# Hidden maxima taken from magnitudes one butterfly level earlier, the last level scaled, and rounding in one pass

### What is the reference?

```python
def act_quant(x):                      # one step size for each row
    scale = 127.0 / clip(max(abs(x), axis=-1, keepdims=True), EPS)
    return clip(round(x * scale), -128.0, 127.0) / scale

def h_bitlinear(x, w):
    return act_quant(fwht(x)) @ weight_quant(w).T

# hidden_states (256 rows of a core, 512), w_gate and w_up (2048, 512), w_down (512, 2048)
gate = h_bitlinear(hidden_states, w_gate)
up = h_bitlinear(hidden_states, w_up)
return h_bitlinear(silu(gate) * up, w_down)   # fwht, maximum and rounding of 2048-wide rows
```

### Which lines change?

For each row tile, ScalarE takes the magnitudes of the values below the last butterfly level. One VectorE instruction adds the magnitudes of each pair and takes the maximum, which is that of the last level's output, as max(|a+b|, |a-b|) = |a| + |b|. The step size is thus known before the last level, which multiplies its sums and differences by the inverse step size as it writes them. Rounding is then one pass (add and take away the shift constant): three of the four half row tiles on GpSimd, one on VectorE; before, ScalarE and VectorE did it in two passes. The 128-wide Hadamard products alternate between banks 7 and 1. The last level, magnitudes and maximum of the first row tile come in the sixth step, before the eighth product; before, the last level came there and the maximum after the eighth product. The second half of the second row tile is turned and multiplied before the first half.

```diff
+        if x == 6:
+            absolute(0, 1024, 1024, 4)
         y = x - 1
         if 0 <= y < NX:
             w.wait_ge(S_["utr"], y + 1)
             w.wait_ge(S_["uhad"], y - 1)
             e.activation(K.ut[:, y % 2, :], K.PS[6][:], ACT.Copy).then_inc(S_["ut"], 1)
+        if x == 5:
+            absolute(0, 0, 1024, 2)
+        if x == NX + 1:
+            absolute(1, 0, 1024, 6)
...
+    def absolute(t, first, n, told):
+        w.wait_ge(S_["lev"], told)
...
+        c = slice(first, first + n)
+        e.activation(K.u[:, 0, c], below(K, t)[:, c], ACT.Abs).then_inc(S_["abs"], 1)
...
+    def top(t):
+
+        z, so_far = K.u[:, 0, :], 0.0
+        parts = ((0, 1024, 2),) if t == 0 else ((512, 512, 4), (0, 512, 5))
+        for first, n, told in parts:
+            to = K.tops[:, 0:1] if first else K.sc[0][:, t, 7:8]
+            w.wait_ge(S_["abs"], told)
+            w.wait_ge(dc.sem, dc.n)
+            dc.inc(e.tensor_tensor_reduce(z[:, first:first + n], z[:, first:first + n], z[:, 1024 + first:1024 + first + n], 1.0, so_far, ALU.add, ALU.max, to))
+            so_far = to
+        step_size(e, w, dc, K, 0, t, 4, EPS / C11, "ams")
+
     def across(t):
-        butterfly(e, w, dc, K, t, 3, 0, HID)
...
+        a, b, inv = below(K, t), hidden(K, t), K.sc[0][:, t, 5:6]
+        w.wait_ge(S_["lev"], 4 * t + 4)
+        for h, op in ((1, ALU.subtract), (0, ALU.add)):
+            c, rest = slice(1024 * h, 1024 * h + 1024), K.tops[:, 1 + h:2 + h]
+            e.tensor_tensor_reduce(b[:, c], a[:, 0:1024], a[:, 1024:2048], inv, 0.0, op, ALU.max, rest).then_inc(S_["cross"], 1)
 
     for x in range(NX + 2):
         if x < NX:
             gate_up_vector(e, w, K, 0, x)
         if x == 6:
+            top(0)
             across(0)
-        if x == 7:
-            top(0)
+            w.wait_ge(S_["cross"], 2)
...
+def whole_crossed(e, w, K, t, h):
+
+    S_, c = K.S, slice(1024 * h, 1024 * h + 1024)
+    w.wait_ge(S_["cross"], 2 * t + 2 - h)
+    e.tensor_scalar(K.ub[:, t, c], hidden(K, t)[:, c], MAGIC, -MAGIC, ALU.add, ALU.add).then_inc(S_[f"ub{t}{h}"], 1)
...
+def feed0_out(K, x):
+    return K.PS[(7, 1)[x % 2]]
```

More of the change, by code:

```diff
@@ L682, in gate_up_tensor, with place @@
         m.then_inc(S_[f"{told}{o}"], 1)
+def place(o, t, h):
+    return 2 * t + (1 - h if (o, t) == (0, 1) else h)
 def half_bank(K, h):
@@ L693, in back @@
     w.wait_ge(S_[f"xqt{o}"], NT)
-    if o == 0 and h:
+    if o == 0:
         w.wait_ge(S_["uev"], NX)
@@ L699, in back, with down @@
     m.then_inc(S_[f"ubt{o}"], 1)
-def down(e, w, K, o, t, chunks=range(16)):
+def down(e, w, K, o, t, steps=range(16)):
     S_ = K.S
-    for c in chunks:
-        if c % 8 == 0:
-            w.wait_ge(S_[f"uqt{o}"], 2 * t + c // 8 + 1)
+    for i in steps:
+        c = (i + 8) % 16 if (o, t) == (0, 1) else i
+        if i % 8 == 0:
+            w.wait_ge(S_[f"uqt{o}"], 2 * t + i // 8 + 1)
             w.wait_ge(S_[f"tern{o}"], PIECES)
             w.wait_ge(S_[f"th{o}"], NX - 1)
-        m = e.matmul(K.PS[1 + t][:], K.uqt[:, t, c, :], K.wb[8 + c // 4][:, 512 * (c % 4):512 * (c % 4) + 512], start=c == 0, stop=c == 15)
-    if c == 15:
+            if o == 0:
+                w.wait_ge(S_["uev"], NX)
+        m = e.matmul(K.PS[1 + t][:], K.uqt[:, t, c, :], K.wb[8 + c // 4][:, 512 * (c % 4):512 * (c % 4) + 512], start=i == 0, stop=i == 15)
+    if i == 15:
         m.then_inc(S_[f"down{o}"], 1)
@@ L728, in silu, with hidden, below, whole_scalar @@
     e.activation(K.th[:, k2, :], K.PS[2 + 2 * k2][:], ACT.Silu, scale=K.sc[o][:, t, 2:3]).then_inc(S_[f"th{o}"], 1)
-def hidden(K, o, t):
-    return K.v[:] if o == 0 and t == 1 else K.u[:, t, :]
-def shift_scalar(e, w, K, o, t, h):
-    S_, c = K.S, slice(1024 * h, 1024 * h + 1024)
[L739 to L746, removed]
+def hidden(K, t):
+    return K.v[:] if t == 1 else K.u[:, t, :]
+def below(K, t):
+    return K.u[:, t, :] if t == 1 else K.v[:]
+def whole_scalar(e, w, K, t, h):
+    S_, c = K.S, slice(1024 * h, 1024 * h + 1024)
+    w.wait_ge(S_[f"um{t}"], h + 1)
     e.activation(K.ub[:, t, c], K.u[:, t, c], ACT.Identity, bias=K.nmagic[:]).then_inc(S_[f"ub{t}{h}"], 1)
@@ L752, in columns @@
     S_ = K.S
-    w.wait_ge(S_[f"ubt{o}"], 2 * t + h + 1)
+    w.wait_ge(S_[f"ubt{o}"], place(o, t, h) + 1)
     e.activation(K.uqt[:, t, 8 * h:8 * h + 8, :], half_bank(K, h).rearrange("p (j n) -> p j n", n=128), ACT.Copy).then_inc(S_[f"uqt{o}"], 1)
@@ L796, in quantise, with shift_vector, whole_vector @@
     e.tensor_scalar(K.xb[:, t, :], K.xq[:, t, :], -MAGIC, None, ALU.add).then_inc(S_[f"xb{o}"], 1)
-def shift_vector(e, w, K, o, t, h):
+def shift_vector(e, w, K, t, h):
     S_, c = K.S, slice(1024 * h, 1024 * h + 1024)
-    e.tensor_scalar(K.u[:, t, c], hidden(K, o, t)[:, c], K.sc[o][:, t, 5:6], MAGIC, ALU.mult, ALU.add).then_inc(S_[f"um{t}{h}"], 1)
-def whole_vector(e, w, K, o, t, h):
+    e.tensor_scalar(K.u[:, t, c], K.u[:, t, c], K.sc[1][:, t, 5:6], MAGIC, ALU.mult, ALU.add).then_inc(S_[f"um{t}"], 1)
+def whole_vector(e, w, K, t, h):
     S_, c = K.S, slice(1024 * h, 1024 * h + 1024)
-    w.wait_ge(S_[f"um{t}{h}"], o + 1)
+    w.wait_ge(S_[f"um{t}"], h + 1)
     e.tensor_scalar(K.ub[:, t, c], K.u[:, t, c], -MAGIC, None, ALU.add).then_inc(S_[f"ub{t}{h}"], 1)
+def whole_crossed(e, w, K, t, h):
+    S_, c = K.S, slice(1024 * h, 1024 * h + 1024)
+    w.wait_ge(S_["cross"], 2 * t + 2 - h)
+    e.tensor_scalar(K.ub[:, t, c], hidden(K, t)[:, c], MAGIC, -MAGIC, ALU.add, ALU.add).then_inc(S_[f"ub{t}{h}"], 1)
 def weight_factors(e, w, K, o):
@@ L900, in feed0_hadamard @@
     w.wait_ge(S_["ut"], x + 1)
-    w.wait_ge(S_["uev"], x)
+    w.wait_ge(S_["uev"], x - 1)
     w.wait_ge(S_["had2"], 4)
@@ L906, in feed0_hadamard @@
         if x < 4:
-            m = e.matmul(K.PS[7][:, c], ut[:, c], K.had, start=True, stop=True)
+            m = e.matmul(feed0_out(K, x)[:, c], ut[:, c], K.had, start=True, stop=True)
         else:
-            m = e.matmul(K.PS[7][:, 256 * (j // 2):256 * (j // 2) + 256], ut[:, c], K.had2[:, j % 2, :], start=j % 2 == 0, stop=j % 2 == 1)
+            m = e.matmul(feed0_out(K, x)[:, 256 * (j // 2):256 * (j // 2) + 256], ut[:, c], K.had2[:, j % 2, :], start=j % 2 == 0, stop=j % 2 == 1)
     m.then_inc(S_["uhad"], 1)
@@ L932, in feed0_tensor @@
     back(e, w, K, 0, 0, 0)
-    keep_warm(e, K, 14, 6)
     back(e, w, K, 0, 0, 1)
+    keep_warm(e, K, 8, 6)
+    down(e, w, K, 0, 0, range(0, 8))
+    keep_warm(e, K, 8, 6)
+    down(e, w, K, 0, 0, range(8, 16))
+    keep_warm(e, K, 12, 6)
+    back(e, w, K, 0, 1, 1)
     keep_warm(e, K, 4, 6)
-    down(e, w, K, 0, 0)
-    keep_warm(e, K, 10, 6)
     back(e, w, K, 0, 1, 0)
-    back(e, w, K, 0, 1, 1)
+    keep_warm(e, K, 4, 6)
     down(e, w, K, 0, 1)
@@ L950, in feed0_scalar @@
     codes(e, w, K, 0, 0)
+    def absolute(t, first, n, told):
+        w.wait_ge(S_["lev"], told)
+        if t:
+            w.wait_ge(S_["ub00"], 1)
+            w.wait_ge(S_["ub01"], 1)
+        c = slice(first, first + n)
+        e.activation(K.u[:, 0, c], below(K, t)[:, c], ACT.Abs).then_inc(S_["abs"], 1)
     for x in range(NX + 2):
@@ L960, in feed0_scalar @@
             e.activation(K.ut[:, y % 2, :], K.PS[6][:], ACT.Copy).then_inc(S_["ut"], 1)
+        if x == 5:
+            absolute(0, 0, 1024, 2)
+        if x == NX + 1:
+            absolute(1, 0, 1024, 6)
         y = x - 2
-        if y == NX - 1:
-            shift_scalar(e, w, K, 0, 0, 0)
-            whole_scalar(e, w, K, 0, 0, 0)
         if 0 <= y < NX:
@@ L967, in feed0_scalar @@
             w.wait_ge(S_["utr"], y + 1)
[L968 to L973, removed]
+            e.activation(K.u[:, y // 4, 512 * (y % 4):512 * (y % 4) + 512], feed0_out(K, y)[:], ACT.Copy).then_inc(S_["uev"], 1)
+    columns(e, w, K, 0, 0, 0)
+    absolute(1, 1536, 512, 7)
+    absolute(1, 1024, 512, 8)
+    columns(e, w, K, 0, 0, 1)
     magnitude(e, w, K, 1, 0)
-    for h in range(2):
+    for h in (1, 0):
         columns(e, w, K, 0, 1, h)
@@ L985, in butterfly, with butterfly_told @@
     dc.inc(e.tensor_tensor(b[:, :, 0], a[:, :, 0], a[:, :, 1], ALU.add))
+def butterfly_told(e, w, dc, K, t, first):
+    a, b = (z[:, first:first + 1024].rearrange("p (two d) -> p two d", two=2) for z in ((K.u[:, 0, :], K.v[:]) if t == 0 else (K.v[:], K.u[:, 1, :])))
+    w.wait_ge(dc.sem, dc.n)
+    e.tensor_tensor(b[:, 1], a[:, 0], a[:, 1], ALU.subtract).then_inc(K.S["lev"], 1)
+    e.tensor_tensor(b[:, 0], a[:, 0], a[:, 1], ALU.add).then_inc(K.S["lev"], 1)
 def feed0_vector(e, w, dc, K):
@@ L1006, in feed0_vector @@
         quantise(e, w, dc, K, 0, t, K.PS[(1, 6)[t]][:])
-    def across(t):
-        butterfly(e, w, dc, K, t, 3, 0, HID)
-    def top(t):
-        w.wait_ge(dc.sem, dc.n)
-        largest(e, w, dc, K, 0, t, 4, hidden(K, 0, t), EPS / C11, "ams")
+    def top(t):
[4 more added lines that the diff above has]
+            w.wait_ge(S_["abs"], told)
+            w.wait_ge(dc.sem, dc.n)
```

(25 more changed lines are left out.)

### What does the profiler show before the change?

The page is one execution under the profiler, slowest core; times in us unless marked ns, Lnnn a source line. Parts: engine busy times, 40 slices in busy tenths (PEclk is TensorE's granted clock), DMA queues, the critical chain, the costliest instruction groups (busy, mean ns, idle before and its releaser), DMA issues.

```text
span 359.2 us, 4967 instructions; the slowest of 8 cores (354.7 to 359.2 us)
## 1 busy us (share of the span) xinstructions
PE 268.6 (75%) x1562; PEld 212.8 (59%) x1562; DVE 287.8 (80%) x844; ACT 243.4 (68%) x387; POOL 142.3 (40%) x131
## 2 busy tenths in 40 slices
PE   6402201008899899874889999999999998999986
PEld 5101101007666686662668989898989897778443
DVE  4999999999948997652687888788878888659892
ACT  3479999998166477661566666666677765686672
POOL 1014994710100001151234447677766665451440
PEclk9855555556999999997899999999999999999999
DMA  8999995000000299995957627364554443000001
GB/s 183 322 338 311 338 322 175 0 2 0 2 0 2 55 274 327 328 327 118 315 127 262 173 99 174 122 158 165 139 183 119 146 120 88 1 2 0 2 0 58
DMA packets 12153, 52.75 MB, mean 147 GB/s; under 512 B 1632, under 2 KB 2144, under 8 KB 9056
## 3 DMA queue, kind: packets, MB, share of 16 engines
q1 hardware_dynamic: 11840, 52.30, 48.3%
q10 hardware_dynamic: 288, 0.14, 0.2%
HBM read 45.63 MB, written 0.52 MB: 128 GB/s over the span
## 4 chain that ended last, share of the span: by engine, by line
PE 46%; DVE 26%; DMA 12%; issue 8%; ACT 6%; SPq 1%; DVEq 0%; ACTq 0%
DVE marks L529 9%; DMA kk<-kk 4%; PE ps L1106 4%; PE ps L1098 4%; PE ps L681 4%; DMA wf<-in_wff 4%; PE ps L1131 3%; PE ps L710 2%; PE ps L1145 2%; DMA ra<-in_wa 2%; PE ps L1124 2%; PE ps L1125 2%; PE ps L1139 2%; PE ps L1140 2%; PE ps L1176 2%
## 5 line engine op out<-in xcount | busy, mean ns | idle before, releaser
L380 POOL TENSOR_SCALAR wf<-wf,winv 128x2048 f32<-128x2048 f32 x24 | 48.4, 2025 | 47.6 <-DVE e L1359 31.3
L529 DVE TENSOR_SCALAR_CACHE_REDUCE marks<-level,mid 128x512 bf16<-128x512 f32 x75 | 55.5, 741 | 0.7
L387 ACT ACTIVATE wb<-wf,nmagic 128x2048 bf16<-128x2048 f32 x24 | 47.5, 1993 | 0.0
L340 ACT ACTIVATE junk<-wf 128x2048 bf16<-128x2048 f32 x24 | 45.6, 1901 | 0.3 <-DMA wf<-in_wff 0.3
L395 PE MATMUL ps<-onesf 128*128 128x128 f32 x202 | 28.2, 302 | 19.9 <-DVE cc L591 18.8
L395 PEld LDWEIGHTS ps<-onesf 128*128 128x128 f32 x202 | 27.2, 216 | 20.7 <-DVE cc L591 18.9
L357 PE MATMUL ps<-wsum,onesf 128*128 128x1 f32 x24 | 5.6, 355 | 45.3 <-ACT junk L340 45.3
L1463 POOL TENSOR_TENSOR r<-r,r 128x768 f32<-128x768 f32 x16 | 29.3, 1833 | 15.6 <-DVE r L1385 15.6
L1453 POOL TENSOR_TENSOR wql<-ra,wqh 128x512 fp32r<-128x512 f32 x16 | 20.6, 1286 | 33.1 <-ACT wqh L1281 33.1
L1348 DVE TENSOR_REDUCE nm<-ps 128x1 f32<-128x512 f32 x32 | 20.7, 686 | 15.2 <-PE ps L1125 15.1
L357 PEld LDWEIGHTS ps<-wsum,onesf 128*128 128x128 f32 x24 | 5.3, 328 | 46.3 <-ACT junk L340 46.3
(11 more groups left out here) (259 smaller groups left out, 761.6 us busy)
## 6 DMA issues: line engine op xcount, KB each, us to landing
wf<-in_wff SPq DMA_DIRECT2D x24, 1024.0 KB, 20.1
ra<-in_wa SPq DMA_DIRECT2D x16, 512.0 KB, 5.0
rb<-in_wb SPq DMA_DIRECT2D x16, 512.0 KB, 4.9
kk<-kk SPq DMA_DIRECT2D x24, 256.0 KB, 5.3
tabs<-in_tabs SPq DMA_DIRECT2D x1, 768.0 KB, 25.6
X<-in_x SPq DMA_DIRECT2D x1, 512.0 KB, 7.2
ktab<-in_kvtabT SPq DMA_DIRECT2D x1, 512.0 KB, 28.3
kvtab<-in_kvtab SPq DMA_DIRECT2D x1, 512.0 KB, 27.9
```

The costliest lines, as they stand in the source:

```text
L340: e.activation(K.junk[:], K.wf[i][:], ACT.Abs, accum_out=K.wsum[o][:, i:i + 1]).then_inc(S_[f"mag{o}"], 1)
L380: e.tensor_scalar(K.wf[i][:], K.wf[i][:], K.winv[o][:, m:m + 1], MAGIC, ALU.mult, ALU.add).then_inc(S_[f"wround{o}"], 1)
L387: e.activation(K.wb[i][:], K.wf[i][:], ACT.Sign, bias=K.nmagic[:]).then_inc(S_[f"tern{o}"], 1)
L529: dc.inc(e.tensor_scalar(K.marks[:, t, :], K.level[:, t, :], K.mid[:, t:t + 1], None, ALU.is_lt, ALU.add, accum_out=K.cnt[:, t:t + 1]))
```

### What were the times without the change?

| | |
|---|---|
| time, median of 2 runs | 359.84 us (359.83 to 359.85) |
| time of the profiled execution | 360.97 us |
| its span on the slowest core | 359.2 us |
| TensorE matmuls busy | 268.6 us (75%) |
| VectorE busy | 287.8 us (80%) |
| ScalarE busy | 243.4 us (68%) |
| GpSimd busy | 142.3 us (40%) |
| DMA, mean over the span | 147 GB/s |

### What happened to the run time?

Run time went up by 1.0%.

| | before | after |
|---|---|---|
| time, median | 360.38 us (10 runs) | 363.76 us (11 runs) |
| ratio to before | 1 | 1.0103, 95% interval 1.0088 to 1.0117 |
| profiled span, slowest core | 359.2 us | 362.1 us |
| VectorE / ScalarE / GpSimd busy | 287.8 / 243.4 / 142.3 us | 286.4 / 241.4 / 156.8 us |

What follows compares the result with a forecast made beforehand. The stage was taken to end as late as the eighth gated product starts the next stage's loads; 0.9 + 0.6 + 1.2 + 0.6 = 3.3 us ahead of it gave 359.8 + 3.3 = 363.1 us, range 359.8 to 366.0 us.

Steps and rivals of the forecast that it cites:

- The loads set the end: End of the feed-forward stage: as late as the eighth gated product, at 122.37 us before, starts the next stage's loads.
- the later eviction: VectorE before the eighth product: ScalarE's half-tile magnitudes precede the eviction awaited at 115.03 us, adding some 0.9 us.
- waiting for magnitudes: Sixth step: the second half of the magnitudes lasts beyond the seventh product, so VectorE waits 0.6 us.
- the pair sums with their maximum: VectorE before the eighth product: adding pairs and taking their maximum over 1024 columns costs about 1.22 us.
- the step size: VectorE before the eighth product: working out the step size adds about 0.6 us.
- The last level's two passes: VectorE before the eighth product: the last butterfly level stays two passes of 1.2 us, adding nothing to the sum.
- Nothing counted for the tail: Work after the eighth product: the maximum, rounding pass and bank wait taken out there count for none of the time.
- the step that took the tail to be shorter after the change: After the last product: a tail shorter by some 2 us of the maximum and the rounding.
- The rival: Queue has slack or attention wins back its delay; the shorter tail counts, giving 358 us; no separate chance given.
- The predicted chain: After the loads' issue: first weight piece lands 13.06 us later, ScalarE sums magnitudes (2.00 us), then turns second-row-tile columns.

### Why was the prediction right?

The prediction (363.1 us, slower by 0.9%) was right in its direction and size: measured was a ratio of 1.0103. The main cause of the slowdown is that the eighth gated product, behind which all loads of the next stage wait, comes 3.5 us later, and the attention behind the stage waits for copies (kk, its keys) that stand in the queue behind those loads.

- **The loads set the end.** The prediction said that the stage ends as late as the product starts the loads. It held. In the changed kernel the first load is issued at 125.9 us instead of 122.4 us and the first kk copies are there at 168.9 us instead of 164.7 us (medians of the cores), and on core 4 TensorE stands idle before the first scores, for 5.06 us before and 2.45 us after, so these wait for the copies in both kernels. Holding back only the loads of the kernel before by 2.8 us, with no engine's work changed, cost 3.1 us (ratio 1.0089, where the whole change has 1.0103). Issuing two weight pieces 6.1 us earlier in the changed kernel brought the ratio down to 1.0024.
- **What moved the product.** The prediction's sum was 0.9 us for the later eviction, 0.6 us waiting for magnitudes, 1.2 us for the pair sums with their maximum and 0.6 us for the step size: 3.3 us. Measured on one core were 0.54, 0.47, 1.27 and 0.58 us, 2.9 in all, and 0.7 us that weren't in the sum: a subtraction of 256 columns that took 1.13 us in place of 0.43, while GpSimd was rounding (so on all eight cores). The last level's two passes added the last 0.1 us. The loads started 3.55 us later on that core. That the total came so near was in part luck: the eviction's term was 0.4 us too large, and this one was missing.
- **Nothing counted for the tail.** The prediction took the work between the product and the issue of the kk copies, the tail, to gain nothing, and this held: with the tail made 3.0 us shorter in the changed kernel (one rounding pass moved from GpSimd to VectorE, 12 warm-up multiplications left out), the ratio was 1.0121, no better than 1.0103. But the step that took the tail to be shorter after the change, by some 2 us of the maximum and the rounding, failed. The tail grew: kk was issued at 155.2 us instead of 148.7 us, 3 us beyond the delay of the product. GpSimd's rounding passes over 1024 columns took 4.4 us each in the mean, ScalarE's magnitudes of the second row tile and the last eviction behind them waited for the second of them, and TensorE's last transposes for the third. The lower clock that TensorE was granted after 3.6 us of idling cost the tail at most 0.5 us, as the cores with a higher one show.
- **The rival.** The rival was that the queue has slack and the tail counts. Where kk is there in time, the first maximum of the attention's scores comes 15.35 us after the issue of its copies. By that the tail alone would have given 164.1 us before, 4.9 us under the measured 169.0 us, and 170.6 us after, 2.1 us under 172.7 us (medians of the cores). So in neither kernel did the tail decide, but for one of the eight cores after, and it is nearer than foreseen. A tail 10.8 us later, in the kernel before, did decide and cost 1.3%; and with the first loads issued 6.1 us earlier in the changed kernel the tail decided too, since taking 3.4 us off it then gained 0.43%.
- **ScalarE's magnitudes of the first weight piece.** The predicted chain ran through them: the piece lands, ScalarE sums its magnitudes, and only then copies the columns of the second row tile. After the change the magnitudes end at 141.2 us, and the columns start at 144.85 us, behind TensorE's transposes, so this link was no longer part of the chain. The prediction had no term for it, so the sum didn't change.

What stays open: kk landed 4.2 us later where the loads' start moved 3.5; with the shorter tail it landed hardly earlier (168.7 against 168.9 us), so the tail isn't the reason. Which part of the pass makes GpSimd slow (bfloat16 output, two immediate additions) wasn't tried.

### What carries over to other kernels?

Before work is moved ahead of an instruction, look at who waits for it: here the loads of the next stage wait for the last product of this one, the queue is full for some 35 us behind it, and the 3.5 us put before the product cost 3.7 us, while three microseconds taken off the chain behind it gained nothing. A full queue hides a compute chain up to a margin that can be read, by adding the length of each path to its own start; both should be written down, as the second is next in line when the first is mended. Where the change lost 1%, moving the start of the loads alone gained: two weight pieces issued ahead of the others made the kernel before 0.5% faster.

### What did the runs show of the hardware?

GpSimd's one pass of two immediate additions, 128x1024 float32 to bfloat16, took 4.16 to 4.62 us. In the same trace it did a multiplication and addition over 128x1024, float32 to float32, in 1.12 us, and the same over 128x2048 in 2.03 us. So it isn't the length that is dear. Nor can VectorE's traffic be most of it: in 3.25 us of the second of the two passes (127.2 to 131.3 us) VectorE was idle, and it took 4.16 us against 4.62 us of the first. The groups of instructions by form, after:

```profile
L821 POOL TENSOR_SCALAR ub<-u 128x1024 bf16<-128x1024 f32 x2 | 8.8, 4390 | 0.0
L821 POOL TENSOR_SCALAR ub<-v 128x1024 bf16<-128x1024 f32 x1 | 4.6, 4581 | 0.0
...
L807 POOL TENSOR_SCALAR u<-u,sc 128x1024 f32<-128x1024 f32 x2 | 2.2, 1118 | 1.9 <-DVE told L784 1.9
```

The Trainium skill (GPSIMD Engine Reference, section "Engine selection") calls GpSimd roughly line-rate for one input; the float32 form is not far from that (1.12 us against 0.75 us of VectorE in the kernel before), and this one is (4.4 us against VectorE's 0.65 us).

About 1.1 us after the start of a GpSimd pass, single VectorE instructions were stretched, on all eight cores alike: the subtraction of 256 columns above (1.13 us for 0.43), and VectorE's own rounding of 1024 columns (1.40 us, where two took 1.30 us before). With the GpSimd pass beside that rounding moved to VectorE, the stretch was gone: the two roundings took 1.28 us together. For the subtraction no run took GpSimd away, so its cause is argued only. The five butterfly instructions behind that subtraction, from 124.8 to 127.8 us, kept their time under the same passes. The Trainium skill (GPSIMD Engine Reference, section "Key points") says that the two engines share interfaces to the on-chip memory, so that VectorE instructions with two inputs there, or in a two-port mode, contend. The trace bears this out for the one subtraction, which has two inputs, and not for the five butterflies, which have two as well; in which mode the rounding ran, with its one input, is not shown.

After idling, TensorE comes back at a lower granted clock on most cores. Busy time by stretch of the slowest core, after (the columns as above):

```profile
118.00:123.00 5.00, 4.10 (x21) 2.42 (x18) 4.42 (x12) 3.69 (x6) 1.63 (x2) 1.00 0.01 2
123.00:127.00 4.00, 1.10 (x5) 1.10 (x6) 3.93 (x8) 0.00 (x0) 4.00 (x1) 0.72 0.01 2
127.00:133.00 6.00, 5.78 (x17) 4.31 (x15) 1.61 (x4) 2.44 (x4) 4.34 (x2) 0.62 1.01 272
133.00:139.00 6.00, 5.44 (x49) 4.61 (x50) 5.02 (x14) 3.39 (x5) 0.82 (x1) 1.00 1.03 315
```

After 3.6 us in which TensorE waited for the product, the mean granted clock was 0.62 of full speed from 127 to 133 us, and the 16 Hadamard multiplications took 5.77 us, where they took 3.9 us (1.92 and 1.96) before, at the full clock of 2.4 GHz. By the 5.77 us, about half of them ran at the lower level, 1.2 GHz (an estimate). The same wait of 3.6 us was followed by 0.60 to 0.83 on six other cores, and by 1.00 on core 1. There the multiplications took 3.62 us, and it helped little, as core 1 shows (ScalarE, then TensorE, after):

```profile
130.82 1.06 ACT L977 ACTIVATE u<-u 128x1024 f32<-128x1024 f32 x1 [2.51 <-POOL ub L821]
131.78 0.58 ACT L999 ACTIVATE u<-ps 128x512 f32<-128x512 f32 x1
...
125.30 0.66 PE L904 MATMUL ps<-CST,u 128*128 128x128 f32 x4 [3.61 <-DVE u L768]
125.79 3.62 PE L925 MATMUL ps<-had,ut 128*128 128x256 f32 x16
132.51 1.05 PE L703 MATMUL ps<-identb,ub 128*128 128x128 bf16 x16 [3.10 <-ACT u L999]
```

From the turning of the last chunk (L904) to the next transposes (L703) it is 7.2 us at the full clock on core 1, 7.2 us on five cores at 0.73 to 0.83, and 7.7 us on the two slowest (0.60 and 0.62). So the lower clock cost the tail at most 0.5 us; on the six faster cores what binds is GpSimd's second rounding pass, which ScalarE waited for, with the last eviction behind it.
